# Three of four token tiles of the last feed-forward part are started inside the attention loop before it

**Profiler page.** One profiled execution on the slowest core, in us unless ns is written; L12 is line 12 of the kernel. 1 busy time (PEld: TensorE's weight loads), 2 busy tenths in 40 slices (PEclk: granted clock), 3 DMA queues, 4 the chain that ended last, 5 costly groups with the idle time before them and its releaser, 6 DMA issues.

```text
span 922.4 us, 10241 instructions
## 1 busy us (share of the span) xinstructions
PE 792.5 (86%) x3568; PEld 569.5 (62%) x3568; DVE 617.5 (67%) x891; ACT 537.7 (58%) x1004; POOL 246.4 (27%) x150
## 2 busy tenths in 40 slices
PE   5566999999999998747777778999999999999952
PEld 2344666566565655434666654788888888888731
DVE  2845889899899963473676756757777677561137
ACT  1333666666665550223677734978979879677311
POOL 4241000000000010000000010667667677678400
PEclk9666999999999999756899868999999999999965
DMA  5515546445435113310000000001001010000000
GB/s 131 132 45 123 114 104 139 107 93 136 112 78 120 41 32 110 130 28 23 1 0 1 1 25 2 27 2 46 21 27 46 2 47 21 2 21 22 1 0 10
DMA packets 48201, 48.95 MB, mean 53 GB/s; under 512 B 32110, under 2 KB 41782, under 8 KB 48149
## 3 DMA queue, kind: packets, MB, share of 16 engines
q1 hardware_dynamic: 42885, 45.71, 20.1%
q10 hardware_dynamic: 5265, 2.60, 1.1%
HBM read 28.67 MB, written 0.50 MB: 32 GB/s over the span
## 4 chain that ended last, share of the span: by engine, by line
PE 68%; DVE 16%; ACT 9%; DMA 3%; issue 2%; POOL 1%; ACTq 0%; POOLq 0%; DVEq 0%
PE ps L900 12%; PE ps L747 12%; PE ps L837 5%; PE ps L711 4%; PE ps L884 4%; PE ps L885 4%; PE ps L886 4%; PE ps L639 4%; PE ps L733 3%; PE ps L922 3%; DMA scratch<-SH 3%; PE ps L1098 2%; DVE MX L1700 2%; PE ps L1106 2%; PE ps L811 1%
## 5 line engine op out<-in xcount | busy, mean ns | idle before, releaser
L629 POOL TENSOR_TENSOR PL<-P,PH 125x896 fp32r<-125x896 f32 x96 | 208.9, 2176 | 117.0 <-ACT PH L1382 116.8
L747 PE MATMUL ps<-prob_room,CX 125*97 125x448 f32 (+1 forms) x384 | 175.8, 540 | 0.0
L1256 ACT ACTIVATE prob_room<-ps,col_top 125x448 f32<-125x448 f32 x192 | 119.7, 632 | 47.8 <-PE ps L733 47.5
L1742 DVE SCALAR_TENSOR_TENSOR prob_room<-prob_room 125x448 f32<-125x448 f32 x192 | 112.2, 618 | 22.5 <-ACT prob_room L1256 16.0
L1673 DVE TENSOR_REDUCE MXC<-ps 128x2 f32<-128x1000 f32 (+1 forms) x77 | 88.3, 1147 | 53.1 <-PE ps L837 53.1
L1379 ACT ACTIVATE P<-ps,col_top 125x896 f32<-125x896 f32 x96 | 96.9, 1009 | 42.0 <-PE ps L886 41.3
L1700 DVE TENSOR_REDUCE MX<-ps 112x1 f32<-112x1500 f32 x64 | 109.3, 1712 | 15.7 <-PE ps L711 14.8
L733 PE MATMUL ps<-QS,KS 98*125 98x224 f32 x384 | 116.8, 387 | 1.2 <-DMA QS<-scratch 1.2
L733 PEld LDWEIGHTS ps<-QS,KS 98*125 98x125 f32 x384 | 71.1, 191 | 58.1 <-issue 47.5
L1382 ACT ACTIVATE PH<-ps,col_top 125x896 fp32r<-125x896 f32 x96 | 96.0, 1000 | 0.0
L711 PE MATMUL ps<-KS,QS 96*112 96x500 f32 x192 | 71.5, 483 | 6.0 <-DVE MX L1700 6.0
(11 more groups left out here) (372 smaller groups left out, 1452.5 us busy)
## 6 DMA issues: line engine op xcount, KB each, us to landing
KS<-KH SPq DMA_DIRECT2D x64, 187.5 KB, 3.8
RB<-scratch SPq DMA_DIRECT2D x14, 448.0 KB, 4.0
KS<-KL SPq DMA_DIRECT2D x32, 187.5 KB, 3.9
raw<-in_ctx_dram SPq DMA_DIRECT2D x8, 562.5 KB
CX<-in_ctx_dram SPq DMA_DIRECT2D x7, 562.5 KB
prob_room<-scratch SPq DMA_DIRECT2D x16, 224.0 KB, 3.1
wide_room<-in_L_attn_Whg_dram SPq DMA_DIRECT2D x4, 768.0 KB, 7.6
prob_room<-in_L_attn_Wo_dram SPq DMA_DIRECT2D x4, 384.0 KB, 8.2
```

Source lines behind the costliest of these rows:

```text
L629: pool.tensor_tensor(PL[g % 3][:, :, :], P1[g % 2][:, :, :], PH[g % 3][:, :, :].bitcast(F32), ALU.subtract).then_inc(on("p_split"), 1)
L747: mm(bank(6 + half, n)[0:CA, :], CX0[b % 4][:, kt, :], P[:, i % PB, 0:n], start=(kt == 0), stop=(kt == KT - 1)).then_inc(on("p_used"), 1)
L1256: fn(P[:, i % PB, 0:HALF], bank(3 + i % SB, HALF)[0:KP, :], ACT.Exp, bias=col_top[0:KP, 0:1]).then_inc(on("p_made"), 1)
L1742: stt(P[:, i % PB, 0:HALF], P[:, i % PB, 0:HALF], TOP_EXP, LB[half][0:KP, :], ALU.min, ALU.max).then_inc(on("p_clipped"), 1)
```

**Old kernel.**

- time, median of 3 (lowest to highest): 921.91 us (920.73 to 922.26)
- profiled execution: its time, its span: 924.08 us, 922.4 us
- mean granted TensorE clock: 0.905 of full speed
- TensorE matmul busy: 792.5 us, 86%
- VectorE busy: 617.5 us, 67%
- ScalarE busy: 537.7 us, 58%
- GpSimd busy: 246.4 us, 27%
- chain that ended last, by engine: TensorE 68%, VectorE 16%, ScalarE 9%

**Reference program.**

```python
x = x + _L1_xattn_ref(_layernorm(x, axis=-1), ctx_768, ...)   # 8 batches, 16 heads, softmax over 1500 rows; out @ Wo
x = x + _L1_ffn_ref(_layernorm(x, axis=-1), w_gate, w_up, w_down)

def _act_quant(x):                                            # per token
    scale = 127.0 / jnp.clip(jnp.max(jnp.abs(x), axis=-1, keepdims=True), 1e-05)
    return jnp.clip(jnp.round(x * scale), -128.0, 127.0) / scale
def _bitlinear(x, w):
    return jnp.einsum('bsi,oi->bso', _act_quant(x), _weight_quant(w))
gate = jax.nn.silu(_bitlinear(x, w_gate))
up = _bitlinear(x, w_up)
return _bitlinear(gate * up, w_down)                          # hidden size 512
```

**Modification.** Tiles 0 to 2 hold the tokens of batches 0 to 5, whose attention is finished when the last batch runs. The head projection is split: batches 0 to 5 (336 columns, in bank 0) go into the last batch's steps 0 to 3, batches 6 and 7 (112 columns, in bank 4) come behind the loop. X is turned for three tiles at step 5, VectorE centres and quantises them in the loop, ScalarE makes the root at step 8, and the gate and up products of tiles 0 and 1 stand between the last value products. Tile 3 is normalised by itself behind the loop, between the steps of tiles 1 and 2. The order of all engines behind the loop is new, two table loads of ScalarE are placed by hand, and the output is stored in two parts, tiles 0 to 2 and tile 3.

```diff
+EARLY_TILES = 3
+PAIR = ((0, 1), (2, 3), (6, 7), (0, 1))
+X_HEADS, X_TURN, X_ROOT = 4, 5, 8
# SyncE
-            sp.wait_ge(on("y_out"), TT)
-            sp.dma_start(out..., yo[:, :, :]).then_inc(on("stored"), 16)
+            for part in range(2):
+                t0, t1 = tiles_of(part)                  # (0, 3), then (3, 4)
+                sp.wait_ge(on("y_out"), t1)
+                sp.dma_start(rows[:, t0:t1, :], yo[:, t0:t1, :]).then_inc(on("stored"), 16)
# TensorE
+            BE = 2 * EARLY_TILES
+            def early_heads(kt):
+                if kt == 0:
+                    pe.wait_ge(on("u_normal"), B + BE)
+                last = out_heads(1, 0, BE, range(X_HEADS * kt, X_HEADS * kt + X_HEADS), 0)
+                if kt == H // X_HEADS - 1:
+                    last.then_inc(on("xo_made"), 1)
+            def x_turn(part):
+                pe.wait_ge(on("ln_in"), 6 + part)
+                t0, t1 = tiles_of(part)
+                for t in range(t0, t1):
+                    last = flip(bank(1 + 4 * part, C, C * (t - t0))[0:TOK, :], X[:, TOK * t:TOK * t + TOK])
+                last.then_inc(on("tail_pe"), 1)
+            def xq_turn(part):
+                pe.wait_ge(on("tail_dve"), 3 * part + TAIL_DVE["xq_quant"] + 1)
...
             def attend1(src):
...
                         if kt == TURN01 and b + 2 < B:
                             turn01(b + 2)
-                for kt in range(KT - LAG, KT):
-                    values(B - 1, kt)
-                last_batch(1)
+                        if b == B - 1 and kt < H // X_HEADS:
+                            early_heads(kt)
+                        if b == B - 1 and kt == X_TURN:
+                            x_turn(0)
+                xq_turn(0)
+                values(B - 1, KT - 2)
+                gate_up(0)
+                values(B - 1, KT - 1)
+                gate_up(1)
+                finish(1, B - 1, "den")
+                gate_up(2)
+                finish(1, B - 1, "spread")
...
+            tq_turn(0)
             pe.wait_ge(on("u_normal"), 2 * B)
-            out_heads(1, B - 1, B, range(H)).then_inc(on("xo_made"), 1)
...
+            out_heads(1, BE, B, range(H), 4).then_inc(on("xo_made"), 1)
+            down(0)
+            x_turn(1)
+            tq_turn(1)
+            down(1)
+            xq_turn(1)
+            gate_up(3)
+            for t in range(2, TT):
+                tq_turn(t)
+                down(t)
# ScalarE
+                        if b == B - 1 and kt == X_ROOT:
+                            x_root(0)
...
+            xq_copy(0)
+            for t in range(EARLY_TILES):
+                gate(t)
+            act.preload_act_table_set(EXP_LN_SET)
+            tq_copy(0)
+            tq_copy(1)
+            x_root(1)
+            act.preload_act_table_set(SIGMOID_SET)
+            xq_copy(1)
+            gate(3)
+            tq_copy(2)
+            tq_copy(3)
# VectorE
+                        if b == B - 1 and kt == X_TURN:
+                            add_attended(0)
+                            x_centre(0)
+                            x_quant(0)
                         if b and kt == NORMAL:
...
+            ffn_products(0)
+            finish(1, B - 1, B - 1, "den")
+            ffn_quant(0)
+            finish(1, B - 1, B - 1, "spread")
+            ffn_products(1)
+            ffn_quant(1)
+            add_attended(1)
+            output(0)
+            x_centre(1)
+            ffn_products(2)
+            x_quant(1)
+            ffn_quant(2)
+            output(1)
+            ffn_products(3)
+            ffn_quant(3)
+            output(2)
+            output(3)
```

More of the change, by code:

```diff
@@ L67 @@
 EXP_LN_SET = "natural_log_exp_and_others"
+SIGMOID_SET = "sigmoid_and_others"
 VECTORS = [("L0_attn_qkv_b", 3), ("L0_attn_p1_b", 1), ("L0_attn_p2_b", 1), ("L0_xattn_bq", 1), ("L0_xattn_bo", 1),
@@ L333, in decoder_kernel, with part_of, tiles_of @@
         tst = sb("tst", [TOK, 8, TT])
-        g1s = room(PQ, 0, (2, I1))
+        g1s = [room(PQ, 0, (2, I1))[:, 0, :], room(PQ, 0, (2, I1))[:, 1, :], room(PO, TT * C, (1, I1))[:, 0, :]]
+        def part_of(t):
+            return int(t >= EARLY_TILES)
+        def tiles_of(part):
+            return (EARLY_TILES, TT) if part else (0, EARLY_TILES)
         tq1 = sb("tq1", [TOK, I1], BF16)
@@ L528, in _ @@
                     shift_row(b + 1)
-            sp.wait_ge(on("y_out"), TT)
-            sp.dma_start(out.rearrange("b q c -> (b q) c").rearrange("(t p) c -> p t c", p=TOK), yo[:, :, :]).then_inc(on("stored"), 16)
-            sp.wait_ge(on("stored"), 16)
+            rows = out.rearrange("b q c -> (b q) c").rearrange("(t p) c -> p t c", p=TOK)
+            for part in range(2):
+                t0, t1 = tiles_of(part)
+                sp.wait_ge(on("y_out"), t1)
+                sp.dma_start(rows[:, t0:t1, :], yo[:, t0:t1, :]).then_inc(on("stored"), 16)
+            sp.wait_ge(on("stored"), 32)
         @block.gpsimd
@@ L909, in finish @@
                     for r in range(NR):
-                        last = mm(bank(2, 1, r), UBS[(1 - l) * (B - 1) % 2][:, 128 * r:128 * r + 128], pick_den[:, :], start=True, stop=True)
+                        last = mm(bank(2 + 2 * l, 1, r), UBS[(1 - l) * (B - 1) % 2][:, 128 * r:128 * r + 128], pick_den[:, :], start=True, stop=True)
                     last.then_inc(on("den_made"), 1)
@@ L915, in finish, with out_heads @@
                     for r in range(NR):
-                        last = mm(ps[0:CA, 128 * r:128 * r + 128], DN[:, r:r + 1].to_broadcast([128, CA]), ident[:, :], start=True, stop=True)
+                        last = mm(ps[0:CA, 2048 * l + 128 * r:2048 * l + 128 * r + 128], DN[:, r:r + 1].to_broadcast([128, CA]), ident[:, :], start=True, stop=True)
                     last.then_inc(on("spread_made"), 1)
-            def out_heads(l, b0, b1, heads):
+            def out_heads(l, b0, b1, heads, at=5):
@@ L920, in out_heads, with last_batch @@
                 w = b1 - b0
                 for h in heads:
-                    last = mm(bank(5, Q * w, Q * b0), VO[l][:, h, :], QT[:, b0:b1, Q * h:Q * h + Q], start=(h == 0), stop=(h == H - 1))
+                    last = mm(bank(at, Q * w, Q * b0), VO[l][:, h, :], QT[:, b0:b1, Q * h:Q * h + Q], start=(h == 0), stop=(h == H - 1))
                 return last
[L925 to L932, removed]
+            def last_batch():
+                pe.wait_ge(on("u_normal"), B - 1)
+                out_heads(0, 0, B - 1, range(3))
+                finish(0, B - 1, "den")
+                out_heads(0, 0, B - 1, range(3, 6))
+                finish(0, B - 1, "spread")
+                out_heads(0, 0, B - 1, range(6, H))
@@ new lines, in xq_turn, with gate_up @@
+            def xq_turn(part):
+                pe.wait_ge(on("tail_dve"), 3 * part + TAIL_DVE["xq_quant"] + 1)
+                t0, t1 = tiles_of(part)
+                for t in range(t0, t1):
+                    last = flip(bank(1 + 4 * part, 56, 56 * (t - t0)).bitcast(BF16), xq1[:, t, :], identb)
+                last.then_inc(on("tail_pe"), 1)
+            def gate_up(t):
+                pe.wait_ge(on("tail_act"), 3 * part_of(t) + TAIL_ACT["xq_copied"] + 1)
+                if t == 2:
+                    pe.wait_ge(on("u_copied"), 4 * B)
+                if t == 3:
+                    pe.wait_ge(on("y_out"), 1)
+                for n in range(2):
+                    last = mm(bank(PAIR[t][n], I1)[0:TOK, :], xqT[:, t, :], f1T[:, n, :, :], start=True, stop=True)
+                last.then_inc(on("gu1_made"), 1)
@@ new lines, in tq_turn, with down @@
+            def tq_turn(t):
+                pe.wait_ge(on("tq_quant"), t + 1)
+                for j in range(4):
+                    last = flip(bank(PAIR[t][0], 56, 64 * j).bitcast(BF16), tq1[:, 128 * j:128 * j + 128], identb)
+                last.then_inc(on("tq_turned"), 1)
+            def down(t):
+                pe.wait_ge(on("tq_copied"), t + 1)
+                for j in range(4):
+                    last = mm(bank(PAIR[t][1], C)[0:TOK, :], tqT[:, j, :], f1T[:, 2, j, :], start=(j == 0), stop=(j == 3))
+                last.then_inc(on("d1_made"), 1)
@@ L957, in attend0 @@
                     a_values(B - 1, i)
-                last_batch(0)
+                last_batch()
             def attend1(src):
@@ L1371, in root, with x_root, xq_copy, gate @@
                 fn(cst[:, 3, :], cst[:, 2, :], ACT.Exp, scale=-0.5).then_inc(on("c_rstd"), 1)
+            def x_root(part):
+                t0, t1 = tiles_of(part)
+                act.wait_ge(on("tail_dve"), 3 * part + TAIL_DVE["t_var"] + 1)
+                fn(tst[:, 2, t0:t1], tst[:, 1, t0:t1], ACT.Ln, scale=1.0 / C, bias=col_eps[0:TOK, 0:1]).then_inc(on("tail_act"), 1)
+                act.wait_ge(on("tail_act"), 3 * part + TAIL_ACT["t_log"] + 1)
+                fn(tst[:, 3, t0:t1], tst[:, 2, t0:t1], ACT.Exp, scale=-0.5).then_inc(on("tail_act"), 1)
+            def xq_copy(part):
+                t0, t1 = tiles_of(part)
```

(86 more changed lines are left out.)

**After the run.** Faster: a run takes 1.1% less time than it did.

The changed kernel takes 910.45 us in the median (908.49 to 916.63 us) beside 922.06 us for the kernel before: a ratio, from the means of five runs each, of 0.9885, with a 95% interval of 0.9849 to 0.9921. About eleven and a half microseconds are gone: a small gain, 1.2%, but clear of the noise.

A forecast was written before the change was run, and what follows sets the result against it. It took full TensorE in the last batch, then a 55.2 us unoverlapped chain over TensorE, ScalarE and VectorE, as limits. 921.9 us, less 24.2 us behind the loop, plus 10.4 us in it, gave 908.1 us; range 903 to 913 us.

The forecast's parts named there:

- Early heads at 9.8 us, together 10.4 us in the loop: Last batch: 32 early head instructions add 9.8 us to full TensorE; with three turns of X and quantised rows, 10.4 us.
- tile 0's gate and up products between the last value products cost nothing: Loop's end: gate and up products of tiles 0 and 1 fall into waits for GpSimd and cost nothing.
- Normalising goes into VectorE's idle time: Last batch: normalising three tiles, 0.69 us per wide operation before the change, fits where VectorE is idle.
- the prediction's own way to a slower end: In the loop: TensorE stands 25 us at a turn until VectorE and ScalarE have normalised; about 933 us, slower at 0.03.
- 31.0 us behind the loop: After the last value product: the remaining chain takes 31.0 us for 55.2 us, 24.2 us less.
- The spread, set at 1.69 us: Behind the loop: the spread at 1.69 us, within 3.9 us for copies, denominators, spread and its product.
- The last store, set at 2.9 us: End of the span: the output's store takes 2.9 us, as in the kernel before.
- the last quantisation, 916.70 to 917.13 us, in two of its terms: Behind the loop: four tile steps, 899.53 to 917.13 us, 17.6 us; last turn to output, 2.7 us, from 916.70 us.

**Why the prediction was right, and where its sum was off.**

The prediction was 908 us, between 903 and 913 us, faster; the kernel took 910.45 us. Its mechanism holds: the work behind the loop is a chain in which one engine waits for the other, and the gain is VectorE's work laid beside TensorE's. From the loop's first GpSimd subtraction to the end the kernel went from 343.3 to 331.6 us, all of it in the last batch (30.4 to 43.9 us) and behind it (55.2 to 30.1 us).

**The main cause, in three parts.** Splitting the projection and moving six batches of it into the loop, by itself, made the kernel slower: 928.9 us, a ratio of 1.0062, and 348.2 us for the stretch, 4.9 us more. Normalising three tiles inside the loop as well, with the first gate and up products, brought it to 338.5 us, 9.7 us less; 3.3 us of that are the small heads, which took 7.17 us at a granted clock of 0.50 with the projection alone and 3.82 us at 1.00 here. Doing the products and the quantisation of two tiles beside denominators, spread and small heads, instead of behind them, took another 6.8 us, to 331.6 us. So 4.9 us lost, 9.7 and 6.8 us gained: 11.6 us. The projection is only what lets VectorE start early. The second part also holds the output's two stores and ScalarE's placed table loads, which were not tried apart (before, one such load of 1.28 us stood on the chain that ended last). The stretches come from one trace of each kernel; by the median times, in two series, 5.4 us are lost and 7.9 and 10.6 us gained. So both parts of VectorE's work gain and the projection alone loses, but which of the two is the larger is not settled.

**Early heads at 9.8 us, together 10.4 us in the loop: right for the work.** Eight head instructions took 2.42 us, about 0.30 us each, and the loop's steps grew by 9.3 us in sum. TensorE was full there, as the prediction read from its busy time. That tile 0's gate and up products between the last value products cost nothing fits too: with the turn moved two steps ahead, the last batch, which holds them, grew by 10.05 us.

**"Normalising goes into VectorE's idle time": put at nothing, and mis-sized.** The idle time was there, but GpSimd's subtractions ran through nearly all of it, 2.13 us in each 2.43 us, and VectorE's operations with two inputs in SBUF and its tensor_scalar operations, when begun under one, stood still until it had ended. Between the turn of X and the quantised rows VectorE took 18.4 us, 2.1 us of them waiting for ScalarE's root. The part behind the root took 9.9 us; with the subtractions of these steps cut to a few columns it took 3.3 us. TensorE, which takes its work in order, therefore stood 3.8 us at the turn of the quantised rows, and the last batch cost 13.5 us more in place of 10.4 us. With the turn moved two steps ahead the wait fell to 0.75 us, the extra cost of the last batch to 10.05 us, and the kernel took 906.37 us. This wait is the prediction's own way to a slower end, TensorE standing at a turn until VectorE has normalised, put there at 25 us and here 3.8 us long.

The Trainium skill, "SBUF — State Buffer", section "Who interferes with whom", states this as a rule: VectorE and GpSimd share a pair of SBUF ports, held for a whole instruction by whichever starts first, and VectorE contends for it with an operation in a 2-port mode, or with two SBUF inputs beside a GpSimd operation that reads SBUF, and not with a reduction. The trace agrees: 2.18 us against 0.56 us for the same multiplication, and 0.55 us for a reduction either way.

**31.0 us behind the loop: 30.1 us measured.** Two terms inside it are off in opposite directions. The spread, set at 1.69 us, took 3.22 us at a granted clock of 0.54, and VectorE waited 1.39 us for it. The last store, set at 2.9 us, now carries one tile of four, and the span ends 2.0 us after the last output. The sum also counted the last quantisation, 916.70 to 917.13 us, in two of its terms, 0.4 us too much. That the sum comes so near is in part luck: the last batch cost 3.1 us more than was summed, and the end 0.9 us less.

The views of the transfers, the changed kernel's two stores first, then the one of before (line, queue, size, median us from issue to landing):

```profile
out_dram<-PO SPq DMA_DIRECT2D x1, 168.0 KB, 2.2
out_dram<-PO SPq DMA_DIRECT2D x1, 56.0 KB, 1.6
```

```profile
out_dram<-PO SPq DMA_DIRECT2D x1, 224.0 KB, 2.5
```

**What stays open.** Why the spread runs at the lower clock. With the long wait in front of it, it took 3.22 us in the changed kernel and 1.75 us with the steps of tiles 0 and 1 put behind; without that wait, 3.28 us with the turn moved ahead and 1.77 us with GpSimd's subtractions cut. The wait does not decide it. Why the small heads run at the lower clock with the projection alone is open as well. And the whole times of one kernel spread over up to 8 us (908.49 to 916.63 us for the changed one), while the loop's first seven batches take 257.7 us in every trace; the difference between the profiled executions lay ahead of the loop, where the granted clock changes level many times.

**What to carry to other kernels.**

An engine that is idle in a stretch is not free in it: look who else runs there, and whether the operations to be moved wait for it; a short chain of small VectorE operations under a GpSimd that is busy for nine tenths advances by little more than one blocked operation per GpSimd instruction. Moving work of a full engine from one place to another gains nothing by itself, and can cost: here the stretch became 4.9 us longer, 3.3 us of it small products at the lower clock; the gain is in what another engine may then start. Put a wait of an engine that works in order as late, and its input as early, as the loop's steps allow: three constants were worth 3.3 us here (331.6 to 328.3 us).

**What the runs showed of the hardware.**

- A tensor_scalar operation on three elements per partition took 1.42 us beside a GpSimd subtraction and 0.17 us without one; another, on 384 elements, took 2.11 and 0.36 us: the wait goes by what is left of the subtraction, not by the size of the operation that waits. The profile counts it as VectorE's busy time.
- It goes the other way too: a GpSimd subtraction that began 0.19 us after a VectorE multiplication of 1.08 us took 2.84 us in place of 2.13 us.
- 32 equal head instructions took 3.83 us at a granted clock of 1.00 and 7.17 us at 0.50, in the same place behind the loop; ahead of the slow ones TensorE had only the spread, already at 0.68, and a wait of 1.19 us; ahead of the fast ones it had a spread at 0.54 and a wait of 0.99 us.
